# Linear attention in sixteen feature steps a batch: row-tiled projection, split reciprocals and the next batch's heads placed between the steps

**Profile.** How to read it: one execution, slowest core, us unless ns; L and a number is a source line. 1 busy time by engine, 2 the same in 40 slices (tenths; PEclk the granted TensorE clock), 3 DMA queues, 4 the chain that set the end, 5 groups by cost and what they waited for, 6 DMA issues and landing times. The chain is left out here.

```text
span 2217.6 us, 26676 instructions
## 1 busy us (share of the span) xinstructions
PE 1617.6 (73%) x8604; PEld 1250.7 (56%) x8604; DVE 1311.9 (59%) x2608; ACT 866.2 (39%) x1524; POOL 613.8 (28%) x406
## 2 busy tenths in 40 slices
PE   2889888897598809999999401334159999999970
PEld 0425243342487708888888300224159899999970
DVE  6374656647466557777777566898523434343465
ACT  0474746656233304445554102212133535344320
POOL 0001010100213454444444473413710111110146
PEclk7899999999699959999999755555579999999995
DMA  6600000000001154444444231011222212222125
GB/s 218 251 1 0 1 0 0 0 1 1 29 1 38 42 204 143 142 142 151 151 149 136 64 93 71 0 38 39 95 89 71 77 42 86 72 84 86 47 81 164
DMA packets 116359, 171.81 MB, mean 77 GB/s; under 512 B 9912, under 2 KB 84024, under 8 KB 116032
## 3 DMA queue, kind: packets, MB, share of 16 engines
q1 hardware_dynamic: 104000, 137.37, 18.8%
q0 software_dynamic: 12288, 33.57, 4.7%
HBM read 108.73 MB, written 62.18 MB: 77 GB/s over the span
## 5 line engine op out<-in xcount | busy, mean ns | idle before, releaser
L2123 PE MATMUL ex_gp<-ex_hT,w_part 128*128 128x432 f32 x1152 | 248.7, 371 | 27.1 <-DVE ex_aT L2227 25.3
L2123 PEld LDWEIGHTS ex_gp<-ex_hT,w_part 128*128 128x128 f32 x1152 | 221.5, 195 | 42.8 <-DVE ex_aT L2227 31.1
L2152 PE MATMUL ex_yp<-ex_aT,w_part 128*128 128x432 f32 x1152 | 230.7, 359 | 0.0
L1876 POOL TENSOR_TENSOR w_part<-staging,w_part 128x2048 fp32r<-128x2048 f32 (+1 forms) x44 | 163.2, 3727 | 242.4 <-ACT w_part L1939 242.4
L2152 PEld LDWEIGHTS ex_yp<-ex_aT,w_part 128*128 128x128 f32 x1152 | 214.4, 188 | 8.4
L2181 ACT ACTIVATE ex_gp<-ex_gp 128x432 f32<-128x432 f32 x192 | 99.6, 519 | 294.0 <-PE ex_gp L2123 294.0
L2227 DVE TENSOR_TENSOR ex_aT<-ex_gp,ex_aT 128x432 fp32r<-128x432 f32 x192 | 114.0, 606 | 134.2 <-ACT ex_aT L2185 134.2
L1287 POOL DMA_INDIRECT slots<-dn_hall,put x128 | 133.7, 1045 | 136.1 <-DVEq L1596 99.1
L2089 POOL TENSOR_TENSOR w_part<-staging,w_part 128x2048 fp32r<-128x2048 f32 x14 | 63.9, 4581 | 375.3 <-ACT w_part L2177 375.3
L1983 DVE TENSOR_TENSOR ex_aT<-ex_a,ex_aT 128x512 fp32r<-128x512 f32 x92 | 159.9, 1738 | 2.3
L491 POOL TENSOR_TENSOR at_oT<-at_sums,at_den 128x512 f32<-128x512 f32 x16 | 20.3, 1270 | 454.1 <-DVE at_den L843 427.7
(11 more groups left out here) (293 smaller groups left out, 3142.0 us busy)
## 6 DMA issues: line engine op xcount, KB each, us to landing
slots<-zero SPq DMA_DIRECT2D x70, 256.0 KB, 3.2
staging<-L_ffn_w SPq DMA_DIRECT2D x16, 1024.0 KB, 8.5
staging<-L_ffn_gate_w SPq DMA_DIRECT2D x23, 512.0 KB, 4.7
staging<-L_ffn_up_w SPq DMA_DIRECT2D x23, 512.0 KB, 5.8
staging<-L_ffn_down_w SPq DMA_DIRECT2D x23, 512.0 KB, 6.7
ex_rows<-slots SPq DMA_DIRECT2D x23, 512.0 KB, 4.0
y<-ex_ysb SPq DMA_DIRECT2D x23, 512.0 KB, 3.0
ex_rows<-slots SPq DMA_DIRECT2D x24, 432.0 KB
```

The source lines that it names most:

```text
L1876: i = pool.tensor_tensor(w_part[par][:, 1, c], staging[par][:, c], w_part[par][:, 0, c].bitcast(F32), ALU.subtract)
L2123: mm = pe.matmul(gp[f % NA][:, 0:BLK], w_part[s // NB1 % 2][:, pw, c:c + P], hT[:, ph, k, :], start=k == 0 and q == 0, stop=k == KD - 1 an ...
L2152: mm = pe.matmul(yp[j][:, 0:BLK], w[:, pw, c:c + P], aT[:, pa, k, :], start=k == 0 and q == 0, stop=k == FK - 1 and q == 2)
```

**Starting point.**

| | us |
|---|---|
| median of three executions | 2223.06 (2222.67 to 2232.61) |
| the profiled execution | 2220.44 |
| its span, first to last instruction | 2217.6 |
| attention, from the first key projection to the statistics behind it | 61.83 to 566.17 |
| mean granted TensorE clock over the span, share of full speed | 0.853 |

**Reference program.**

```python
    def _phi(x, rf, m):
        norms_sq = jnp.sum(x * x, axis=-1, keepdims=True)
        proj = jnp.einsum('bhtd,md->bhtm', x, rf)
        scale = jnp.exp(-norms_sq * 0.5) / math.sqrt(m)
        return jnp.concatenate([jnp.cos(proj), jnp.sin(proj)], axis=-1) * scale
    ...
    Q, K, V = (heads(wq), heads(wk), heads(wv))
    Qf = _phi(Q, rf, m)
    Kf = _phi(K, rf, m)
    KV = jnp.einsum('bhnd,bhnv->bhdv', Kf, V)
    QKV = jnp.einsum('bhnd,bhdv->bhnv', Qf, KV)
    K_sum = jnp.sum(Kf, axis=2)
    Z = jnp.maximum(jnp.einsum('bhnd,bhd->bhn', Qf, K_sum)[..., None], 1e-06)
    out = (QKV / Z).transpose(0, 2, 1, 3).reshape(B, T, D)
    return out @ wo.T
```

**Change tried.** The attention is written anew; what it computes is the same. Both kernels have 32-column sums at four column groups.

- **Steps.** A batch is 16 steps: eight of keys (0 to 7, one tile of 128 tokens) and eight of queries (8 to 15, two to each of the four units). A step makes two banks of turns; there are four banks `u` and four buffers `frac`, so that TensorE projects step s+2 while step s is being used. For that `mm` and `dd` shrink to one bank each.
- **Row tiling.** `project` takes 64 rows of the array in one matmul and the other 64 in the next, into different banks, where it took all 128 rows (half of which met zeros of `rf`).
- **Between the steps.** `beside` on TensorE, `between` on VectorE and `evacuate` on ScalarE list by step what else is done: the queries' heads, norms and values in steps 0 to 7, the next batch's transposes, key heads, key norms and first values in steps 7 to 13, and the last batch's output projection and last numerator in steps 0 to 6.
- **Cosine.** The absolute value moves from ScalarE to VectorE (a bitwise and, `distance`), for all key features and half of the query features, behind `between` in VectorE's queue.
- **Reciprocals** are taken in halves of 256 columns (`invert`), one to a step.
- **Norm and gate.** GpSimd makes (x - mean) / std (`normal`), and scale and shift come in with ScalarE's copy of the transposed tokens (`copy_hT`). The gate is multiplied into `wo` once a batch (`gate`), VectorE adds to x straight from PSUM (`add`), and VectorE's L792 and GpSimd's L479 go.
- **Tables.** The floor's and the key weights' exponentials now stand between sines in ScalarE's queue, so four table loads a batch where there were two.

```diff
-                    if u < U_K:
-                        t, j = u // 2, u % 2
-                        pe.matmul(up[u % 2][:, :], qkT[:, 1, j, t * P:(t + 1) * P], rf[:, :],
-                                  start=True, stop=True).then_inc(u_ready, 1)
...
+                if s < KSTEPS:
+                    pe.wait_ge(k_done, b * FILLS + KD * (s // TPG + 1))
+                    for j in range(KD):
+                        for r in range(2):
+                            q = slice(r * ROWS, (r + 1) * ROWS)
+                            i = pe.matmul(bk[r][:, j * 256:(j + 1) * 256], kT[q, j, s * P:(s + 1) * P],
+                                          rf[q, r * 256:(r + 1) * 256], start=True, stop=True)
...
+            def batch(b, first, last):
+                for s in range(STEPS):
+                    if s + 2 < STEPS:
+                        project(b, s + 2)
+                    elif not last:
+                        project(b + 1, s + 2 - STEPS)
+                    beside(b, s, first, last)
+                    if s < KSTEPS:
+                        keys(b, s, first)
...
+            def normal(b):
...
+                    pool.tensor_scalar(h[:, t], x[:, T], mean[:, T:T + 1], rstd[:, T:T + 1], ALU.subtract, ALU.mult
+                                       ).then_inc(h_ready, 1)
...
+            def batch(b, first, last):
+                for s in range(STEPS):
+                    if s == KSTEPS:
+                        copy_sums(b)
+                    features(b, s)
+                    evacuate(b, s, first, last)
...
-                dve.reciprocal(den[:, n % 2], den[:, n % 2]).then_inc(inv_ready, 1)
...
+                d = den[:, n % 2, half * (G // 2):(half + 1) * (G // 2)]
+                dve.reciprocal(d, d).then_inc(inv_ready, 1)
...
+            def distance(b, s):
...
+                    dve.tensor_scalar(t.bitcast(I32), f.bitcast(I32), 0x7FFFFFFF, None, ALU.bitwise_and
+                                      ).then_inc(fabs_ready, 1)
...
+            def batch(b, first, last):
+                for s in range(STEPS):
+                    reduce(b, s, first and s < 2)
+                    between(b, s, first, last)
+                    distance(b, s)
```

More of the change, by code:

```diff
@@ new lines, in turn_sums, with sum_of @@
+            def turn_sums(a, bk):
+                for n in range(4):
+                    i = pe.transpose(bk[:, n * P:(n + 1) * P], sums[:, a, n * P:(n + 1) * P], ident[:, :])
+                i.then_inc(sums_turned, 1)
+            def sum_of(b, n, a, m, ready):
+                j = n % KD
+                for cs in range(2):
+                    for c in range(HP):
+                        i = pe.matmul(acc[a][32 * c:32 * c + 32, :], m[:, j, cs, c].rearrange("p h v -> p (h v)"),
+                                      qf[:, n % 2, c, cs, :], start=cs == 0, stop=cs == 1)
+                i.then_inc(ready, 1)
@@ new lines, in denominator, with numerator, write_out @@
+            def denominator(b, n):
+                pe.wait_ge(feat_ready, 2 * (b * STEPS + KSTEPS + 2 * n) + 4)
+                if n == 0:
+                    pe.wait_ge(kvz_done, b + 1)
+                else:
+                    pe.wait_ge(den_done, b * FILLS + n)
+                sum_of(b, n, 1, kzT, z_ready)
+            def numerator(b, n):
+                if n > 0:
+                    pe.wait_ge(raw_done, b * FILLS + n)
+                sum_of(b, n, 0, kvT, raw_ready)
+            def write_out(t2):
+                for t in (2 * t2, 2 * t2 + 1):
+                    for k in range(KD):
+                        i = pe.matmul(dd[:, (t % 2) * D:(t % 2 + 1) * D], oT[:, t2 // (TPG // 2), k, t % TPG * P:(t % TPG + 1) * P], wo_gated[:, k, :],
+                                      start=k == 0, stop=k == KD - 1)
+                i.then_inc(wo_ready, 1)
@@ L677, in _ @@
             batch(BATCH - 1, False, True)
-            write_last(BATCH - 1)
+            numerator(BATCH - 1, 3)
+            for t2 in range(1, V2):
+                pe.wait_ge(x_done, (BATCH - 1) * V2 + t2)
+                if t2 == 2:
+                    pe.wait_ge(o_done, BATCH * FILLS)
+                write_out(t2)
         @block.scalar
@@ new lines, in statistics, with cap_norms @@
+            def statistics(b, tiles):
+                for t in tiles:
+                    if t % 2 == 0:
+                        dve.wait_ge(x_done, b * V2 + t // 2 + 1)
+                    dve.bn_stats(row(stats, b * TPB + t), row(x, b * TPB + t)).then_inc(stats_done, 1)
+            def cap_norms(b, g, j, bk):
+                dve.wait_ge(nq_ready, b * FILLS + fill(g, j))
+                dve.tensor_scalar(floor[:, j, g * G:(g + 1) * G], bk[:, :], QN_MAX, None, ALU.min).then_inc(nq_done, 1)
@@ L871, in _ @@
             batch(BATCH - 1, False, True)
-            gate_out(NGB - 1, BATCH - 1)
+            raise_to_floor(BATCH - 1, 3, False)
+            invert(BATCH - 1, 3, 0)
+            invert(BATCH - 1, 3, 1)
+            for t2 in range(V2):
+                add(BATCH - 1, t2)
 def phasor(dve, env):
```

790 lines of the change are left out of this document (434 added, 356 removed).

**After the run.** The kernel now needs 2.9% less time.

The changed kernel takes 2160.3 us (median of four executions, 2156.6 to 2165.0) against 2223.5: a ratio of 0.971, interval 0.967 to 0.974. Predicted were 2153, between 2127 and 2192. The profiled execution took 2165.0, span 2163.2. Attention now ends at 509.08 where it ended at 566.17: 57.1 us earlier, 69.6 were predicted. What follows attention takes 1654.1 us, 1651.4 before. The median lies only 7 us above the forecast, but the forecast was reckoned for the profiled execution, as 2151, and that one lies 14 us above it, 12.5 of them in attention. That the median came out nearer is luck: the four executions lie 8 us apart, and the profiled one is the slowest of them.

What follows compares the result with a forecast made beforehand. TensorE's 33 us of heads hid nothing; elsewhere three engines, none full, waited for each other. Start 70, three periods 312 and tail 52.7 made attention 434.7 us against 504.3, 69.6 less: 2153 us, range 2127 to 2192.

Steps and rivals of the forecast that it cites:

- Steps 0 to 7: Key steps of a batch: TensorE sets the pace, its work summing to 48.5 us, 41.5 in the first batch.
- The row-tiled projection at 1.1: TensorE's two projections of a step: 1.1 us, half the streaming plus one change of array shape, against 1.92 before.
- the rival that the halves don't overlap: Row-tiled projections still cost 1.9 us, 7.5 more a batch, 27 in all: 2180 us; chance 0.15.
- What were 33 us of heads now cover the features: Steps 0 to 7: TensorE's 33 us of heads, which hid no other engine's work, now run beside the features.
- The turn: Steps 7 to 9, key sums to first denominator: ScalarE's queue of 13.9 us, 1.3 under the last key sums, leaves 12.4.
- The pairs: Steps 9 to 15, denominator to denominator: three pairs of 12.4, 15.0 and 11.3 us, with the last denominator 40.6.
- The clock's 2.5: Added to each batch: 2.5 us for TensorE's lower clock after the turn and the waits behind it.
- Whole reciprocals would put 1.6 more into each pair's first step: Query pairs: reciprocals taken whole, not in halves, would add 1.6 us to the first step of each pair.
- The start: From first key heads to batch 0's first denominator: 16 us of opening work, 41.5 of steps, 12.4 of turn, together 70.
- The tail: Last batch behind its first denominator: 51 us, including three pairs of 11.3, plus 1.7 for the change of block: 52.7.
- The ring through `mm` and `dd`: Rival: engines wait in a circle through two single banks, key steps take about 12 us, not 6.1: 2340 us; chance 0.06.
- GpSimd and VectorE do collide: Rival: GpSimd's products slow VectorE's chain in steps 10 to 15, some 4 us a batch: 2167 us; chance 0.10.

Runs made afterwards that it cites:

- e2: The changed kernel with projections over all 128 rows again, not row-tiled: 2195.2 us, 0.984 of the kernel before (the unedited changed kernel, run again: 0.972).
- e3: The changed kernel with one of the two matmuls of each query head output left out: 2154.9 us, 0.966 of the kernel before.
- e9: The kernel before the change with row-tiled projections alone, all else as it was: 2242.0 us, 1.007 of the kernel before.
- e7: The changed kernel with ScalarE's floor moved from step 7 to behind the features of step 9: 2155.1 us, 0.968 of the kernel before.
- e10: The changed kernel with each unit's reciprocal taken whole, at the place of the first half: 2170.4 us, 0.975 of the kernel before.
- e5: The changed kernel with VectorE's absolute value of steps 10, 12 and 14 ahead of the raise: 2158.6 us, 0.970 of the kernel before.
- e6: The changed kernel with absolute values of steps 10, 12, 14, then reductions of 11, 13, 15, ahead of the raise: 2145.4 us, 0.964 of the kernel before.

**Why the prediction was right in size, and where it was not.**

The predicted attention, 434.7 us, has become 447.2 (61.83 to 509.08). By its own terms:

- **Steps 0 to 7: 48.5 predicted, 48.3 measured;** key steps 6.6, measured 6.57; the first batch's 41.5, measured 41.4. TensorE's sum was the right model, and e2 and e3 show why: what TensorE saves or spends there shows in the step. The row-tiled projection at 1.1 was right (1.07), and the rival that the halves don't overlap was wrong; its price, 7.5 us a batch (0.8 in nine places is 7.2), was too small: e2 shows 10.1.
- **"What were 33 us of heads now cover the features"** was wrong as a reason. The heads pay their full price in the steps that TensorE paces (e3). What is gained is TensorE's idle time, 19.0 us a batch before and 11.3 now, and 10.3 us of its busy time. That the second counts only because the first was filled is suggested by e9, where shorter projections in the old order gave nothing.
- **The turn: 12.4 predicted, 13.2 measured.** ScalarE's queue sets it, as the rows and e7 show, and its length was right: 13.9 predicted, 13.9 measured from the first table load to the denominator (230.49 to 244.42). What missed is the overlap: 0.7 of it lies under the last key sums, not 1.3. The two copies of transposed tokens ahead of the load take 0.7 each from start to start, not the 0.5 of a copy, and begin only behind TensorE's transposes. Besides, 13.9 less 1.3 is 12.6, not 12.4.
- **The pairs: 40.6 and 2.5 for the clock predicted, 44.4 measured.** The clock's 2.5 lies in the first pair (15.0 for 12.4). The second was right here (15.1), with some luck: the lower clock fell on values beside the chain, and in the first batch, where it lasted longer, the pair took 16.5. The third was the step that missed (12.4 for 11.3). Its chain on VectorE was right: from the denominator at 274.54 the last cosine ends at 285.58, after 11.0. But the pair does not end with that cosine; it ends with a projection and a product on TensorE behind the same chain's fraction (1.07 and 3.55), as the product runs at half clock. At the 1.9 of full clock it would have ended ahead of the cosine, by an estimate from these rows. ScalarE's last cosine of the pair:

```profile
284.25 1.33 ACT L850 ACTIVATE at_qf<-at_qf,half_pi 128x512 f32<-128x512 f32 x2 [0.79 <-DVE at_qf L974]
```

- **"Whole reciprocals would put 1.6 more into each pair's first step"** was wrong: two pairs of three go through TensorE and ScalarE and do not move, and the third moves by 2.7 (e10).
- **The start: 70 predicted, 74.7 measured.** GpSimd's `normal` was said to take at most 1.27 and to cost 0 to 2 us ahead of batch 0; eight take 9.66 there, 1.21 each, and eight take 10.43 beside VectorE's work later, 1.30 each; TensorE waits 2.87 for it, so that key heads start 1.0 later. The first batch's turn adds 0.8 as in the others. The rest is the clock: the first values take 3.78 for 1.9, the key norms 4.8 for 3.5.

```profile
60.91 1.09 PE L516 MATMUL at_mm<-ident,at_h 128*128 128x128 f32 x4 [2.87 <-POOL at_h L477]
...
78.25 3.78 PE L540 MATMUL at_dd<-at_wvT,at_hT 128*128 128x256 f32 x8 [0.46 <-ACT at_ks L785]
```

- **The tail: 52.7 predicted, 54.8 measured.** Its pairs take 12.1, not 11.3, in a ring through VectorE's queue: the denominator (3.6 at low clock, where 1.9 was reckoned) releases the raise; behind the raise stand a half reciprocal, an absolute value, the next reduction, the other half and the second absolute value; that releases the last cosine, and the cosine the next denominator. e5 takes only the first absolute value out of the ring, and the pairs take 11.5 to 11.9; e6 takes the reduction out too, and they take 10.8, 10.0 and 7.9, with denominators of 3.6, 2.6 and 1.9.
- **The slower rivals.** The ring through `mm` and `dd` did not close: no key step waits. GpSimd and VectorE do collide: beside GpSimd's product and `normal` two absolute values take 1.51 where 0.75 is usual, as in all eight key steps of the first batch, through which GpSimd is idle. In the pairs, where the rival put the price, nothing of the kind shows: a step's two roundings take 1.27 to 1.28 beside the products and without them. The Trainium skill, GPSIMD Engine Reference, section Specifications, states contention with VectorE's 2-port modes or two SBUF inputs; the 1.51 agrees if this instruction, with one input, runs in such a mode, which no run here shows. It falls into key steps that TensorE paces, where it costs nothing:

```profile
296.73 1.28 POOL L490 TENSOR_TENSOR at_oT<-at_sums,at_den 128x512 f32<-128x512 f32 x1 [11.39 <-DVE at_den L943]
297.12 1.51 DVE L974 TENSOR_SCALAR at_kf<-at_frac 128x512 int32<-128x512 int32 x2
297.99 10.43 POOL L477 TENSOR_SCALAR at_h<-x,mean,rstd 128x256 f32<-128x256 f32 x8
```

Start 4.7, three periods 5.7 and tail 2.1 are the 12.5 us that were missing. All have one sign. TensorE's sum held where TensorE is full; the rest was too short, mostly since the lower clock was reckoned once a batch and fell in more places, and in the turn by the overlap.

**What to carry to other kernels.**

Find for each stretch the engine that is full; only its work counts there, and there all of it counts: the same shorter projection was worth 26 us in an order in which TensorE is full, and nothing in one in which it waits, though there it also had to wait for two banks at once. In a queue that is worked in order, put what another engine is waiting for ahead of an instruction that itself waits, but not ahead of something that is wanted sooner: the reduction ahead of the raise but behind the absolute value, in three steps, was 0.7 to 0.9% faster; ahead of both, in every step, it was 0.5% slower. Slow, rarely needed work with table loads belongs behind the last instruction that someone waits for, as the floor did at the turn.

**What was not expected of the hardware.**

The granted clock fell a second time in each batch but the last, which has no key norms, some 20 us after the turn, while TensorE was busy throughout. In e6, TensorE is busy 6.68 of 6.70 us at clock 1.00, and then 9.90 of 9.90 at 0.66:

```profile
254.00:260.70 6.70, 6.68 (x40) 1.81 (x40) 6.22 (x8) 3.75 (x8) 0.00 (x0) 1.00 0.00 0
260.70:270.60 9.90, 9.90 (x48) 7.25 (x44) 4.38 (x8) 8.34 (x14) 1.27 (x1) 0.66 0.00 0
```

In it stand the key norms, 32 small records of 128x8 (4.32 us), and behind them a projection at 2.08 (1.07 is usual) and values at 3.73 (1.9 is usual). In the changed kernel the same stretch of the second batch has 0.80 (from 266.14 to 274.54), and that of the first 0.68 (157.0 to 167.4), with the same instructions in the same order. That the key norms are the cause is not shown; whether another place for them would keep the clock up was not tried.
